# Two pairs of token tiles in sequence through head norm, gate and output product

### What is the reference?

```python
q, k, v, u = (split_heads(x @ W) for W in (Wq, Wk, Wv, Wu))
q = relu(q) / SCALE
k = relu(k) / SCALE
kv = einsum('bhlk,bhlv->bhkv', k, v)
out = einsum('bhlk,bhkv->bhlv', q, kv)
out = srms_norm(out) * silu(u)        # norm over the 16 values of a head
out = merge_heads(out) @ Wo
x = x + layernorm(out)                # "update"
# expert block: its input is layernorm(x) ("front")
scores = layernorm(x) @ gate_w.T + gate_b + bias
h = silu(einsum('td,ehd->teh', layernorm(x), w1) + b1)
```

### Which lines change?

In the stage described above every engine's queue is put in another order: the first pair goes through head norm, gate, turn and split before the second pair's head norm; the first pair's update and front norm stand ahead of the second's. GpSimd makes the first pair's front root before the second pair's update root. The `keep_clock` matmuls are placed and counted anew. The head mean's `tensor_scalar` with two constants becomes a `scalar_tensor_tensor`, with its lower bound in a tile `least` that GpSimd fills at the start. Small preparations for the router (`gwh`, `b2h`, `selr`, `gwl`, `b2l`) change places.

```diff
--- before.py
+++ after.py
@@ -91,6 +91,7 @@
         urstd, top = place("urstd", [P, 2, PT], F32, top)
         ushift, top = place("ushift", [P, 2, PT], F32, top)
         offset, top = place("offset", [P, 2, PT], F32, top)
+        least, top = place("least", [P, PT * NH], F32, top)
         neghalf, top = place("neghalf", [P, 4], F32, top)
         colsum, top = place("colsum", [P, NG, 6], F32, top)
         coltot, top = place("coltot", [P, 6], F32, top)
@@ -234,7 +235,7 @@
             return U - UA if U < UB else U - UB if U < UC else U - UC if U < UD else U - UD
 
         names = ("ident_made consts late_consts wk_raw wq_raw wv_raw wc_raw w1_raw w2_raw sel_raw out_stored "
-                 "idle_ready half_ready wa_hi wa_lo "
+                 "idle_ready half_ready least_ready wa_hi wa_lo "
 
                  "f_stats f_mv f_var f_rstd f_xn f_turned f_hi f_lo "
                  "u_turned u_stats u_mv u_var u_rstd u_shift u_off u_added x_shifted end_mean end_centred end_added "
@@ -568,17 +569,16 @@
             pe.wait_ge(S["c_qlo"], 2)
             pe.wait_ge(S["c_sthi"], 1)
             attend_hi(0)
-            attend_hi(1)
             pe.wait_ge(S["c_stlo"], 1)
             attend_lo(0)
+            attend_hi(1)
             attend_lo(1)
-            keep_clock(4, 3)
+            keep_clock(2, 3)
+            keep_clock(1, 3, width=PW)
             for pair in range(2):
                 pe.wait_ge(S["c_gated"], pair + 1)
                 turn_piece(T0 + pair, obuf[:, pair * PT:(pair + 1) * PT]).then_inc(S["o_turned"], 1)
-                if pair == 0:
-                    keep_clock(1, 3)
-            for pair in range(2):
+                keep_clock(1, 3)
                 output_product(pair)
 
 
@@ -614,7 +614,8 @@
                 if c < MC - 1:
                     last.then_inc(S["e_down"], 1)
 
-            keep_clock(5)
+            keep_clock(2)
+            keep_clock(1, width=PW)
             front(FD)
             keep_clock(1)
             pe.wait_ge(S["w1_lo"], KC)
@@ -829,19 +830,22 @@
                 act.wait_ge(S[("c_hrstd0", "c_hrstd1")[pair]], 1)
                 act.activation(hrstd[:, heads], hsum[:, heads], ACT.Sqrt).then_inc(S["c_root"], 1)
 
-            attended(0)
-            attended(1)
-            head_root(0)
-            head_root(1)
-            act.wait_ge(S["sel_raw"], 48)
-            act.activation(selr[:], sel[:], ACT.Copy).then_inc(S["sel_hi"], 1)
-            act.wait_ge(S["late_consts"], 80)
-            act.activation(gwh, gw[:], ACT.Copy).then_inc(S["rt_hi"], 1)
-            act.activation(b2h[:], b2s[:], ACT.Copy).then_inc(S["rt_hi"], 1)
-            for pair in range(2):
+            def output_hi(pair):
                 act.wait_ge(S["o_turned"], pair + 1)
                 act.activation(oh[:, :, pair * PW:(pair + 1) * PW], chunks_of(T0 + pair), ACT.Copy) \
                     .then_inc(S["o_hi"], 1)
+
+            attended(0)
+            head_root(0)
+            attended(1)
+            output_hi(0)
+            head_root(1)
+            act.wait_ge(S["late_consts"], 80)
+            act.activation(gwh, gw[:], ACT.Copy).then_inc(S["rt_hi"], 1)
+            act.wait_ge(S["sel_raw"], 48)
+            act.activation(b2h[:], b2s[:], ACT.Copy).then_inc(S["rt_hi"], 1)
+            act.activation(selr[:], sel[:], ACT.Copy).then_inc(S["sel_hi"], 1)
+            output_hi(1)
             act.preload_act_table(ACT.Silu)
 
 
@@ -1163,8 +1167,9 @@
                 total, root, work = (of_pair(t, pair) for t in (hsum, hrstd, hwork))
                 done = S[("c_hrstd0", "c_hrstd1")[pair]]
                 if k == 0:
+                    dve.wait_ge(S["least_ready"], 1)
                     dve.wait_ge(S["c_hsum"], pair + 1)
-                    ins = dve.tensor_scalar(total, total, 1.0 / HD, 1e-24, ALU.mult, ALU.max)
+                    ins = dve.scalar_tensor_tensor(total, total, 1.0 / HD, least[:], ALU.mult, ALU.max)
                 elif k == 1:
                     dve.wait_ge(S["c_root"], pair + 1)
                     ins = dve.reciprocal(root, root)
@@ -1192,28 +1197,29 @@
                     .then_inc(S["o_lo"], 1)
 
             head_sum(0)
-            head_rstd(0, 0)
+            for k in range(HEAD_OPS):
+                head_rstd(0, k)
+            gate(0)
             head_sum(1)
             head_rstd(1, 0)
-            for pair in range(2):
-                for k in range(1, HEAD_OPS):
-                    head_rstd(pair, k)
-                gate(pair)
             output_lo(0)
+            for k in range(1, HEAD_OPS):
+                head_rstd(1, k)
+            gate(1)
+            update_stats(UC, "wo_done", 1)
+            output_lo(1)
+            add_and_stats(UC, FD)
+            update_stats(UC + 1, "wo_done", 2)
+            front_norm(FD)
+            update_add(UC + 1)
+            front_lo(FD)
+            dve.wait_ge(S["u_added"], UC + 2)
+            front_stats(FD + 1)
             dve.wait_ge(S["rt_hi"], 2)
             dve.tensor_tensor(gwl, gw[:], gwh.bitcast(F32), ALU.subtract).then_inc(S["rt_lo"], 1)
             dve.tensor_tensor(gbs[:], gb[:, 0, :], gb[:, 1, :], ALU.add).then_inc(S["r_bias"], 1)
-            output_lo(1)
-            update_stats(UC, "wo_done", 1)
-            update_stats(UC + 1, "wo_done", 2)
-            add_and_stats(UC, FD)
-            update_add(UC + 1)
-            front_norm(FD)
-            dve.wait_ge(S["u_added"], UC + 2)
-            front_stats(FD + 1)
-            front_lo(FD)
+            dve.tensor_tensor(b2l[:], b2s[:], b2h[:].bitcast(F32), ALU.subtract).then_inc(S["rt_lo"], 1)
             front_norm(FD + 1)
-            dve.tensor_tensor(b2l[:], b2s[:], b2h[:].bitcast(F32), ALU.subtract).then_inc(S["rt_lo"], 1)
             front_lo(FD + 1)
 
 
@@ -1393,6 +1399,7 @@
             pool.wait_ge(S["ident_made"], 1)
             pool.affine_select(ident[:], ident[:], [[1, P]], ALU.not_equal, 1.0, base=0, channel_multiplier=-1) \
                 .then_inc(S["ident_made"], 1)
+            pool.memset(least[:], 1e-24).then_inc(S["least_ready"], 1)
             for e in range(E):
                 pool.memset(iota[:, e:e + 1], float(e)).then_inc(S["r_consts"], 1)
             pool.memset(ebase[:], E_BASE).then_inc(S["r_consts"], 1)
@@ -1449,8 +1456,11 @@
                 pool.wait_ge(S["c_ocopied"], pair + 1)
                 two = slice(pair * PT, (pair + 1) * PT)
                 pool.tensor_tensor(obuf[:, two, :], obuf[:, two, :], us[:, two, :], ALU.mult).then_inc(S["c_ou"], 1)
-            updates(UC)
+            update_rstd(UC)
             front(FD)
+            update_shift(UC)
+            update_rstd(UC + 1)
+            update_shift(UC + 1)
             front(FD + 1)
             shift(0)
             shift(1)
```

### What does the profiler show before the change?

How to read it: one execution, slowest core, us unless ns; L and a number is a source line. 1 busy time by engine, 2 the same in 40 slices (tenths; PEclk the granted TensorE clock), 3 DMA queues, 4 the chain that set the end, 5 groups by cost and what they waited for, 6 DMA issues and landing times.

```text
span 270.2 us, 4049 instructions; the slowest of 8 cores (267.9 to 270.2 us)
## 1 busy us (share of the span) xinstructions
PE 252.6 (93%) x1441; PEld 213.3 (79%) x1441; DVE 180.9 (67%) x404; ACT 122.2 (45%) x214; POOL 98.1 (36%) x136
## 2 busy tenths in 40 slices
PE   6899897999999999999979999999999797999990
PEld 4788457888888888888868888898788365989990
DVE  3699886988989864427884533379744976563645
ACT  1497833465455434332512427453335521463412
POOL 2158457776776850006570005404200345100002
PEclk9799999999999999999999999999999999999997
DMA  6944300232230013000000085000000000000002
GB/s 144 246 128 120 116 0 2 61 115 90 89 94 23 2 44 150 2 0 0 2 0 0 1 236 209 1 2 0 0 2 0 0 0 1 4 0 2 0 0 78
DMA packets 8323, 13.29 MB, mean 49 GB/s; under 512 B 1360, under 2 KB 7392, under 8 KB 8048
## 3 DMA queue, kind: packets, MB, share of 16 engines
q1 hardware_dynamic: 8304, 13.05, 16.2%
HBM read 12.52 MB, written 0.52 MB: 48 GB/s over the span
## 4 chain that ended last, share of the span: by engine, by line
PE 76%; DVE 10%; issue 4%; ACT 4%; POOL 2%; DMA 2%; DVEq 0%; SPq 0%; POOLq 0%; ACTq 0%
PE ps L335 23%; PE ps L337 22%; PE ps L336 22%; PE ps L351 3%; PE ps L345 2%; DMA x<-x_in 2%; DVE xn L900 2%; DVE xl L908 1%; PE ps L596 1%; ACT qT L738 1%; PE ps L490 1%; DVE ps L985 1%; POOL frstd L1323 1%; ACT xh L670 1%; DVE hsum L1167 1%
## 5 line engine op out<-in xcount | busy, mean ns | idle before, releaser
L335 PE MATMUL ps<-xl,wfh 128*128 128x512 f32 (+1 forms) x136 | 52.6, 387 | 2.9 <-DVE hid L1058 1.5
L337 PE MATMUL ps<-xh,wfl 128*128 128x512 f32 (+1 forms) x136 | 52.0, 382 | 0.0
L336 PE MATMUL ps<-xh,wfh 128*128 128x512 f32 (+1 forms) x136 | 51.8, 381 | 0.0
L757 ACT ACTIVATE hh<-hid 128x512 fp32r<-128x512 f32 x32 | 20.2, 632 | 49.3 <-DVE hid L1058 49.3
L1064 DVE TENSOR_TENSOR hl<-hid,hh 128x512 fp32r<-128x512 f32 x32 | 29.8, 930 | 15.4 <-ACT hh L757 15.4
L335 PE MATMUL ps<-wfl,hh 128*128 128x256 f32 x128 | 36.2, 283 | 0.0
L336 PE MATMUL ps<-wfh,hh 128*128 128x256 f32 x128 | 36.2, 283 | 0.0
L337 PE MATMUL ps<-wfh,hl 128*128 128x256 f32 x128 | 36.2, 283 | 0.0
L1378 POOL TENSOR_TENSOR weight<-code,sc 128x384 f32<-128x384 fp8e4 x32 | 32.1, 1024 | 8.9 <-DVE code L960 8.9
L1058 DVE TENSOR_TENSOR hid<-hid,ps 128x512 f32<-128x512 f32 x32 | 21.7, 678 | 19.9 <-PE ps L337 12.6
L335 PEld LDWEIGHTS ps<-xl,wfh 128*128 128x128 f32 x136 | 25.7, 189 | 7.5 <-DVE hid L1058 1.7
(11 more groups left out here) (190 smaller groups left out, 552.0 us busy)
## 6 DMA issues: line engine op xcount, KB each, us to landing
pk<-packed SPq DMA_DIRECT2D x16, 192.0 KB, 2.5
sc<-scales SPq DMA_DIRECT2D x16, 192.0 KB
w1raw<-w SPq DMA_DIRECT2D x1, 1408.0 KB, 8.4
w2raw<-w SPq DMA_DIRECT2D x1, 1408.0 KB, 12.4
x<-x_in SPq DMA_DIRECT2D x4, 256.0 KB, 5.9
wcraw<-wl SPq DMA_DIRECT2D x1, 1024.0 KB, 6.4
waraw<-wqkv SPq DMA_DIRECT2D x3, 256.0 KB, 6.2
out<-x SPq DMA_DIRECT2D x2, 256.0 KB, 2.2
```

Source lines behind the costliest of these rows:

```text
L335: pe.matmul(dst, ah, bl, start=start and k == 0, stop=False, skip_group_check=not group_check)
L336: pe.matmul(dst, ah, bh, start=False, stop=False, skip_group_check=not group_check)
L337: last = pe.matmul(dst, al, bh, start=False, stop=stop and k == n - 1, skip_group_check=not group_check)
L757: act.activation(hh[n % SLOTS][:], hid[par][:], ACT.Copy).then_inc(S["hid_hi"], 1)
```

### What were the times without the change?

| | before |
|---|---|
| median of 3 runs | 271.02 us |
| the profiled execution: time, span of its slowest core | 271.97 us, 270.2 us |
| spans of the eight cores | 267.9 to 270.2 us |
| TensorE busy | 252.6 us (93%) |
| VectorE busy | 180.9 us (67%) |
| ScalarE busy | 122.2 us (45%) |
| GpSimd busy | 98.1 us (36%) |
| TensorE's share of the chain that ended last | 76% |

### What did the forecast say?

The prediction took a chain hopping between VectorE, ScalarE, GpSimd and TensorE as the bound, ended by the gating scores, which need both normalised pairs. Scores 0.7 to 0.8 us earlier gave 271.0 - 0.75 = 270.3 us, range 269.1 to 272.1.

### What happened to the run time?

Slower: a run takes 1.4% more time than it did.

The changed kernel takes 275.42 us (median of 4 runs, 273.05 to 276.65) against 271.50 us for the kernel before beside it (270.91 to 272.18): ratio 1.0138, 95% interval 1.0103 to 1.0173. It is 3.9 us slower. The forecast was 270.3 us, faster by 0.7.

What follows compares the result with a forecast made beforehand.

Steps and rivals of the forecast that it cites:

- the forecast's sum: Whole kernel: 271.0 - 0.75 = 270.3 us, the scores and everything behind them moving 0.7 to 0.8 us earlier.
- the strongest way to a slower kernel: Clock falls near 225 us, some 3 us of expert products run at half speed, time 272 us; slower had chance 0.23.
- less than 2 us of TensorE work in the 6.6 us before the second pair's turn: TensorE waiting longer for the second pair, with fewer filling matmuls: under 2 us of work counted in 6.6 us.
- Its one sign: Early in the kernel before, a stretch with TensorE 0.32 of 2.00 us busy was followed by a granted clock of 0.50.
- Some 3 us at half speed: Expert products after a clock fall near 225 us: some 3 us of them at half speed, giving 272 us.
- The term that was mis-sized in the sum: First pair's head mean on VectorE: 1.18 us beside GpSimd's product, expected to become about 0.2 us.
- the second pair's gate: Gating of the second pair, still behind the first pair's gate: put 0.55 us earlier.
- the second update's root on GpSimd: Behind the first front's root of 0.7 us and more on GpSimd: ends about where it did, 221.4 us, or later.
- the second front norm: Second pair's norm before the scores: near 225.6 instead of 226.31 us, after statistics near 223.4 instead of 224.14.
- The forecast's -0.75 us: Gating scores and everything behind them: 0.7 to 0.8 us earlier, taken as 0.75 off 271.0 us.
- the first pair gains and the end does not get it: First gate near 210.4 instead of 212.98 us, last norm some 2.8 us earlier; TensorE only waits longer for the second pair.

### Why was the prediction wrong?

- **The main cause: the clock fell because TensorE waited with too little to do.** The changed kernel took 275.42 us against 271.50, a ratio of 1.0138. With its order kept, and two and a half more dummy matmuls (512 columns, 0.86 us each) fitted into the two gaps behind the turn of the first pair's front norm, it took 271.92 us, 1.0016 times the kernel before (0.9999 to 1.0034), with a granted clock of 1.00 on all eight cores through the stage (218 to 236 us). The difference of the two ratios is 0.0122 of 271 us: 3.3 us, almost nine tenths of the loss, are clock. In the changed kernel's trace TensorE waited 0.97 and 2.05 us in these gaps, and the granted clock then stood at 0.50, the 1.2 GHz level, on all eight cores: for 3.4 us on seven of them, for 10.2 us on the slowest, while the expert products kept TensorE busy without a pause. The page "TensorE: Matmul & The Clock Gate" of the Trainium skill, in "Part 1: The HAM clock gate", says that half rate is the default and that activity releases it; the trace agrees, since only the activity was changed between 275.42 and 271.92 us.
- **The step that failed: the forecast's sum had no term for the clock.** The sum was 271.0 us less 0.75; a fall of the clock was named beside it, as the strongest way to a slower kernel at 272 us, and slower had a chance of 0.23. The forecast counted less than 2 us of TensorE work in the 6.6 us before the second pair's turn; the trace after has 3.37 us there (core 2), and the clock fell all the same. Its one sign was a stretch early in the kernel before, 0.32 of 2.00 us busy and then a granted clock of 0.50. But the same trace has 0.42 of 2.00 us busy (212 to 214 us, core 1) with the clock at 1.00 behind it, so these rows could decide it neither way, and nothing justified a term of zero. The size was off too. "Some 3 us at half speed" is right for seven cores, whose last addition to x came 1.95 us later, 1.5 us of it by the clock. But the metric is the slowest of eight cores, and the longest stretch counts: 10.2 us at half the clock, and an end 5.05 us later, on one core of the profiled execution. In three of the four runs one or two cores had a mean clock of 0.978 or less and spans of 273.0 to 274.9 us; in the fourth none had, and it took 273.05 us.
- **Either side of the change can make the clock fall; in the new order the gaps decide.** The old order with two fills of dummy matmuls cut to the new number took 273.25 us (ratio 1.0063), and the clock fell on five of eight cores. The new order with those two fills at their old number, and the gaps left open, let it fall on six of eight cores (277.75 us). With the two fills left cut and only the gaps filled it fell on none (271.92 us).
- **The term that was mis-sized in the sum is the head mean.** The forecast took 0.2 us for this small VectorE operation, which had taken 1.18 us before, and so had the first pair a microsecond earlier; it took 1.12 us. GpSimd's product of 1.26 us ran at the same time, and VectorE's operation ended 0.05 us after it. The page "SBUF — State Buffer" of the Trainium skill, in "SBUF: two separate sides", says that VectorE and GpSimd take an exclusive lock on a shared pair of ports, and that a VectorE operation with two inputs in SBUF needs it as well as one in a fast mode. The traces agree: the new operation has a second input in SBUF, the tile of lower bounds, and was held like the old one. With GpSimd's first product cut from 256 to 8 columns of each tile it took 0.19 us (such a kernel leaves out the rest of the product with u, and only measures). With that product only put behind the mean, and more dummy matmuls than the gaps hold, the hold passed to the Newton step, whose operations of 0.19 us took 0.80 and 1.19 us; all marks came 0.7 us later than with these dummy matmuls alone.
- **So the second pair came later, not earlier.** The forecast had the second pair's gate 0.55 us earlier, the second update's root on GpSimd where it was, and the second front norm 0.7 to 0.8 us earlier. They came 0.56, 1.58 and 0.51 us later. The second pair now hangs on the first: GpSimd makes the first front's root before the second update's root, and VectorE's queue has the first pair's steps in front as well. With GpSimd's first product cut to 8 columns and the two gaps filled, the first gate came 0.93 us earlier, the second gate and the second norm 0.92 us, and the kernel took 270.66 us, ratio 0.9979. The forecast's -0.75 us plus these 0.92 us of the held mean is +0.2 us; measured is +0.51 us at the norm and +0.4 us in the time with the clock kept. Of the last 0.3 us, 0.25 lie between the second pair's front statistics and its norm: 2.42 us against 2.17 before, on every core. GpSimd's first operation there took 0.46 us instead of 0.22, and it starts within 0.03 us of a split of 0.42 us on VectorE (`b2l`, for the router) that the change had moved to this place. That this split is the cause was not tested by a run of its own.
- **What was right:** the first pair gains and the end does not get it. Its gate came 1.50 us earlier (2.6 were forecast) and its front norm 2.14 us earlier (2.8 were forecast), and nothing that waits for both pairs moved forward.
- **Left open:** why the clock stays low for 3.4 us on one core and for 10.2 us on another with the same work; and what GpSimd's new order costs by itself, which was not run alone. In the trace 0.75 us of the 1.58 us by which the second update's root ends later lie on GpSimd; how much of that reaches the end is not shown.

### What carries over to other kernels?

When a reordering makes one of two parallel pieces finish early, look at when the later piece finishes, since the join waits for it, and at what the matrix engine does in between: a longer wait there can cost more in clock than the order could ever win. Fill such gaps from the measured length of a dummy matmul, 0.86 us for one of 512 columns in float32 here, so that the fill ends just before the real work is ready; one that was too long cost as much (275.04 us) as the fallen clock (275.42 us). An elementwise product on GpSimd is not free for VectorE beside it: look for small VectorE operations that end together with the GpSimd operation they overlap, and for small GpSimd operations beside a VectorE one.

### What did the runs show of the hardware that was not expected?

- The length of a stretch at the half clock differs between cores that run the same program: 3.4 us on seven cores and 10.2 us on the eighth in one execution; 3.4 us on five, 13.7 us on one and none on two in another, that of the new order with its two cut fills put back. The metric takes the longest.
- In the changed kernel single waits of 0.97 and 2.05 us behind the first front turn came before the fall on all eight cores. The old order with its cut fills has single waits of 2.9 us at two places, and three of its eight cores kept 1.00 from 208 to 240 us all the same. The longest wait alone does not tell whether the clock falls.
- GpSimd is held as well: its product of 512 elements per partition takes 1.26 us where it comes first and 1.80 us where it meets VectorE's gate of 0.69 us.
